# C layers in quarters of TensorE's array, and C of the next tile ahead of the z stage

### What does this kernel compute?

```python
e = stack([tbl_f[ids[:, f]] for f in range(26)], axis=1)          # 1024 x 26 x 32, float32
x1 = einsum('bik,bjk,hij->bhk', e, e, W1) + b1[None, :, None]      # h = 128
x2 = einsum('bik,bjk,hij->bhk', x1, e, W2) + b2[None, :, None]
z = sum(concatenate([x1, x2], axis=1), axis=-1)                    # 1024 x 256
h = concatenate([z, dense_ctx], axis=1)
h = maximum(h @ W_top1 + b_top1, 0)                                # 272 -> 512
h = maximum(h @ W_top2 + b_top2, 0)                                # 512 -> 256
y = h @ W_top3                                                     # 256 -> 1
```

### Which lines change?

C is made in quarters of the array: for each i, a layer takes four matmuls of 64 partitions (two samples) by up to 64 rows of C, on the two halves of the contraction and the two halves of the output rows; BD holds two columns blocks instead of four, and a bank holds 8 i of two samples. The number of copies out of PSUM and their elements per partition stay the same. Five banks serve both layers, the z and MLP accumulators share the other three. CS exists twice, one of them over Tc's place. TensorE's order becomes C layer 1 of tile t+1, mlp2 of t-1, C layer 2 of t+1, mlp3 of t-1, z and mlp1 of t, except that C of tile 7 follows z of tile 6. The linear terms move from VectorE to ScalarE, in between its copies of M, and the first six one-hots are made ahead of W1's preparation; TensorE's one-hot matmuls wait for the tables on a semaphore of their own. The store of the round trip is five transfers instead of three.

```diff
-QUAD = 4
-QUADS = NB // QUAD
+QUADS = 8
...
+C1_HALF = G1_ROWS // 2
+assert G1_ROWS == 2 * C1_HALF and C1_HALF <= 64 < 64 + C1_HALF
+C1_SINGLES = 64 + G1_PAIRS - C1_HALF
+C1_ROWS = 64 + C1_HALF
+SECOND = 19
+LOW_HALF = ROW[SECOND]
+C2_GAP = 64 - LOW_HALF
+assert 0 <= C2_GAP and G2_ROWS - LOW_HALF == 64
+C2_PAIRS = G2_PAIRS + C2_GAP
+C2_ROWS = G2_ROWS + C2_GAP
+CROW = [r + (C2_GAP if y >= SECOND else 0) for y, r in enumerate(ROW)]
+SPAN = 8
...
+HOT_AHEAD = 8
+HOT_FIRST = 6
+HOT_LAST = [5, 13]
...
-        BD = [sb("BD0", [128, NB, Q, L2])[:], sb("BD1", [128, NB, Q, L2])[:]]
+        BD = [sb("BD0", [128, NB, 2, L2])[:], sb("BD1", [128, NB, 2, L2])[:]]
         XT = [sb("XT0", [128, NB, F])[:], cut("XT", "p (i f) -> p i f", f=F)]
-        CS = sb("CS", [128, CSLOTS, TILE])
-        Tc = sb("Tc", [128, SLOTS, H])[:]
+        CS_EVEN = sb("CS_EVEN", [128, CSLOTS, TILE])
+        CS_ODD = sb("CS_ODD", [128, CSLOTS, TILE])
+        Tc = CS_ODD[:, 0:SLOTS, :]
+        CS = [CS_EVEN, CS_ODD]
...
-        pC2 = [bank("pC2a"), bank("pC2b")]
-        pC1 = [bank("pC1a"), bank("pC1b"), bank("pC1c")]
+        pC = [bank(f"pC{b}") for b in range(5)]
         pX, pY, pZ = bank("pX"), bank("pY"), bank("pZ")
-        Z = [pC1[0][:, 0:TILE], pZ[:, 0:TILE]]
-        H1 = [pX, pX, pC1[1], pC1[1]]
+        Z = [pY[:, 2 * TILE:3 * TILE], pZ[:, 0:TILE]]
+        H1 = [pX[:, 0:TILE], pX[:, TILE:2 * TILE], pZ[:, 0:TILE], pZ[:, TILE:2 * TILE]]
         H2 = [pY[:, 0:TILE], pX[:, 0:TILE]]
         Y_ROW = pY[0:1, TILE:2 * TILE]
-        def c_bank(banks, j):
-            return banks[j % len(banks)]
-        def before(banks, j):
-            return len(banks) if j >= len(banks) else QUADS + j - max(i for i in range(QUADS) if i % len(banks) == j)
+        GROUPS = 2 * QUADS
+        def c_bank(u):
+            return pC[u % len(pC)]
+        def emptied_before(t, u):
+            if u >= len(pC):
+                return GROUPS * t + u - len(pC) + 1
+            return GROUPS * (t - 1) + max(v for v in range(GROUPS) if v % len(pC) == u) + 1
...
-            def repack(t, begin=False):
-                sp.wait_ge(c1_out, QUADS * (t + 1))
-                sp.dma_start(packed.rearrange("(l r) b -> r l b", r=G1_PAIRS),
-                             CS[0:G1_PAIRS, C1_AT:C1_AT + L1 - 1, :]).then_inc(g_stored, 16)
+            def repack(t, s, begin=False):
+                if begin:
+                    sp.wait_ge(c_out, GROUPS * t + QUADS)
+                else:
+                    sp.wait_ge(z_psum, 2 * t)
+                pairs = packed.rearrange("(l r) b -> r l b", r=G1_PAIRS)
+                ones = crossed[NBF * A:N_CROSS]
+                sp.dma_start(pairs[0:C1_HALF], CS[s][0:C1_HALF, C1_AT:C1_AT + L1 - 1, :]).then_inc(g_stored, 16)
+                sp.dma_start(pairs[C1_HALF:G1_PAIRS], CS[s][64:C1_SINGLES, C1_AT:C1_AT + L1 - 1, :]
+                             ).then_inc(g_stored, 16)
                 sp.dma_start(crossed[0:NBF * A].rearrange("(l r) b -> r l b", r=A),
-                             CS[G1_PAIRS:G1_ROWS, C1_AT + A - T:C1_AT + L1 - 1, :]).then_inc(g_stored, 16)
-                sp.dma_start(crossed[NBF * A:N_CROSS], CS[0:G1_PAIRS, ONES1, :]).then_inc(g_stored, 16)
-                sp.wait_ge(g_stored, 48 * (t + 1))
-                if begin:
+                             CS[s][C1_SINGLES:C1_ROWS, C1_AT + A - T:C1_AT + L1 - 1, :]).then_inc(g_stored, 16)
+                sp.dma_start(ones[0:C1_HALF], CS[s][0:C1_HALF, ONES1, :]).then_inc(g_stored, 16)
+                sp.dma_start(ones[C1_HALF:G1_PAIRS], CS[s][64:C1_SINGLES, ONES1, :]).then_inc(g_stored, 16)
+                sp.wait_ge(g_stored, 80 * (t + 1))
...
+            one_hot(0, HOT_FIRST)
...
-                        dve.wait_ge(c2_done, QUADS * (t - 1))
+                        dve.wait_ge(c_done, GROUPS * (t - 1))
                     for q in range(Q):
                         r = slice(K * q, K * q + K)
-                        last = nc.vector.tensor_copy(BD[s][r, :, q, u:v], XT[s][r, :, u:v])
+                        last = nc.vector.tensor_copy(BD[s][r, :, q % 2, u:v], XT[s][r, :, u:v])
...
             tile(0, 0, True)
-            linear_terms()
             fold()
...
+            def linear_terms(y):
+                for u, v in parts(first(y), y + 1):
+                    r = CROW[y] + u - first(y) + (0 if group(y) == 2 else ONES1_AT)
+                    nc.scalar.copy(Tc[:, ONES2 if group(y) == 2 else S_PACK - 1, r:r + v - u],
+                                   W1s[:, at(u, y):at(v - 1, y) + 1:step_i(u)]).then_inc(linear_out, 1)
+                for u, v in parts(0, A) if y >= A else []:
+                    r = A * ((y - A) % CROSS) + u
+                    nc.scalar.copy(Tc[:, S_CROSS + (y - A) // CROSS, r:r + v - u],
+                                   W1s[:, at(u, y):at(v - 1, y) + 1:step_i(u)]).then_inc(linear_out, 1)
+            def evict(t, s, layer):
+                at_l, n_l, rows = ((C1_AT, L1, C1_ROWS), (0, L2, C2_ROWS))[layer - 1]
+                by_sample = CS[s][0:rows, at_l:at_l + n_l, :].rearrange("p l (i r q) -> p r i q l", r=2, q=Q // 2)
                 for j in range(QUADS):
-                    act.wait_ge(c1_done, QUADS * t + j + 1)
-                    nc.scalar.copy(CS[0:G1_ROWS, C1_AT:CSLOTS, Q * QUAD * j:Q * QUAD * (j + 1)].rearrange("p l b -> p b l"),
-                                   c_bank(pC1, j)[0:G1_ROWS, 0:QUAD * Q * L1].rearrange("p (b l) -> p b l", l=L1)
-                                   ).then_inc(c1_out, 1)
-                for j in range(QUADS):
-                    act.wait_ge(c2_done, QUADS * t + j + 1)
-                    nc.scalar.copy(CS[0:G2_ROWS, 0:L2, Q * QUAD * j:Q * QUAD * (j + 1)].rearrange("p l b -> p b l"),
-                                   c_bank(pC2, j)[0:G2_ROWS, 0:QUAD * Q * L2].rearrange("p (b l) -> p b l", l=L2)
-                                   ).then_inc(c2_out, 1)
+                    u = QUADS * (layer - 1) + j
+                    act.wait_ge(c_done, GROUPS * t + u + 1)
+                    nc.scalar.copy(by_sample[:, j % 2, SPAN * (j // 2):SPAN * (j // 2 + 1)],
+                                   c_bank(u)[0:rows, 0:2 * SPAN * n_l].rearrange("p (i q l) -> p i q l", q=Q // 2, l=n_l)
+                                   ).then_inc(c_out, 1)
...
+            def steady(t, s):
+                evict(t + 1, s, 1)
+                mlp2(t - 1)
+                evict(t + 1, s, 2)
+                mlp3(t - 1)
                 z_rows(t)
                 mlp1(t)
...
-            def tile(n, s, begin):
-                t = 2 * n + s
-                pe.wait_ge(bd_ready, t + 1)
+            def cube(t, s, layer, begin=False):
+                ready, at_l, n_l = ((bd_ready, T, L1), (p_ready, 0, L2))[layer - 1]
+                halves = (((0, C1_HALF), (C1_HALF, G1_ROWS)),
+                          ((G1_ROWS, G1_ROWS + 64), (G1_ROWS + LOW_HALF, PCOLS)))[layer - 1]
+                pe.wait_ge(ready, t + 1)
                 for i in range(NB):
-                    j = i // QUAD
-                    if i % QUAD == 0 and not (begin and s == 0 and j < len(pC1)):
-                        pe.wait_ge(c1_out, QUADS * t + j + 1 - before(pC1, j))
-                    at1 = Q * L1 * (i % QUAD)
-                    mm = nc.tensor.matmul(c_bank(pC1, j)[0:G1_ROWS, at1:at1 + Q * L1].rearrange("p (q l) -> p q l", l=L1),
-                                          P[s][:, i, 0:G1_ROWS], BD[s][:, i, :, T:L2], start=True, stop=True)
-                    if i % QUAD == QUAD - 1:
-                        mm.then_inc(c1_done, 1)
-                pe.wait_ge(p_ready, t + 1)
-                for i in range(NB):
-                    j = i // QUAD
-                    if i % QUAD == 0 and not (begin and s == 0 and j < len(pC2)):
-                        pe.wait_ge(c2_out, QUADS * t + j + 1 - before(pC2, j))
-                    at2 = Q * L2 * (i % QUAD)
-                    mm = nc.tensor.matmul(c_bank(pC2, j)[0:G2_ROWS, at2:at2 + Q * L2].rearrange("p (q l) -> p q l", l=L2),
-                                          P[s][:, i, G1_ROWS:PCOLS], BD[s][:, i, :, :], start=True, stop=True)
-                    if i % QUAD == QUAD - 1:
-                        mm.then_inc(c2_done, 1)
+                    u = QUADS * (layer - 1) + 2 * (i // SPAN)
+                    if i % SPAN == 0:
+                        if not (begin and u < 4):
+                            pe.wait_ge(c_out, emptied_before(t, u) if u == 0 else emptied_before(t, u + 1))
+                        pe.sem_inc(spans_begun, 1)
+                    at_i = 2 * n_l * (i % SPAN)
+                    for half, (c0, c1) in enumerate(halves):
+                        for r in range(2):
+                            rows = slice(64 * r, 64 * r + 64)
+                            mm = nc.tensor.matmul(
+                                c_bank(u + r)[64 * half:64 * half + c1 - c0, at_i:at_i + 2 * n_l
+                                              ].rearrange("p (q l) -> p q l", l=n_l),
```

(175 more changed lines are left out.)

28 lines of the change are left out of this document (12 added, 16 removed).

### What does the profiler show before the change?

One profiled execution on the slowest core, in us unless ns is written; L12 is line 12 of the kernel. 1 busy time (PEld: TensorE's weight loads), 2 busy tenths in 40 slices (PEclk: granted clock), 3 DMA queues, 4 the chain that ended last, 5 costly groups with the idle time before them and its releaser, 6 DMA issues.

```text
span 293.0 us, 6152 instructions
## 1 busy us (share of the span) xinstructions
PE 258.0 (88%) x2313; PEld 221.3 (76%) x2313; DVE 165.7 (57%) x697; ACT 148.9 (51%) x242; POOL 179.6 (61%) x182
## 2 busy tenths in 40 slices
PE   0099999895058999999999999999999999999997
PEld 0043334495058998999899899989998998999895
DVE  0398746999999997963467255907390936000000
ACT  8603326696024188238706832880595178238703
POOL 5777777777877377777777777777777760000000
PEclk9999999999558999999999999999999999999999
DMA  5893010032031004312600430061044004201400
GB/s 91 227 265 123 13 15 12 13 69 47 9 97 16 4 16 112 91 13 60 145 13 16 100 102 13 17 168 28 12 90 111 13 13 105 70 0 39 135 0 1
DMA packets 28965, 18.19 MB, mean 62 GB/s; under 512 B 4108, under 2 KB 27520, under 8 KB 28949
## 3 DMA queue, kind: packets, MB, share of 16 engines
q1 hardware_dynamic: 23316, 15.08, 19.4%
q0 software_dynamic: 5632, 2.89, 6.5%
HBM read 12.84 MB, written 5.12 MB: 61 GB/s over the span
## 4 chain that ended last, share of the span: by engine, by line
PE 73%; DVE 12%; ACT 8%; DMA 3%; issue 2%; SPq 1%; DVEq 0%
PE pZ L667 21%; PE pC2a L661 10%; ACT CS L555 7%; PE pX L671 5%; PE pC1b L651 4%; PE pC1a L651 4%; PE pC1b L671 4%; DMA cols<-in_vectors 3%; PE pY L635 3%; PE pZ L635 3%; PE pY L714 3%; PE pC1c L651 3%; PE pX L714 2%; PE pC2b L661 2%; DVE P L486 2%
## 5 line engine op out<-in xcount | busy, mean ns | idle before, releaser
L344 POOL DMA_INDIRECT E<-in_tbl,ids_now x132 | 133.8, 1014 | 45.3 <-issue 39.9
L344 POOL DMA_INDIRECT E<-in_tbl,ids_all x44 | 45.1, 1024 | 15.1 <-issue 13.1
L667 PE MATMUL pZ<-CS,arena 124*128 124x128 f32 x416 | 48.6, 277 | 0.0
L667 PEld LDWEIGHTS pZ<-CS,arena 124*128 124x128 f32 x416 | 47.1, 192 | 1.0
L555 ACT COPY CS<-pC2a 124x432 f32<-124x432 f32 x32 | 29.0, 906 | 9.6 <-PE pC2a L661 9.6
L486 DVE TENSOR_TENSOR P<-XT 128x32 f32<-128x32 f32 (+6 forms) x104 | 33.3, 394 | 0.1
L486 DVE TENSOR_TENSOR arena<-arena 128x32 f32<-128x32 f32 (+6 forms) x104 | 33.2, 392 | 0.1
L563 ACT ACTIVATE arena<-pC1a,kb 128x128 f32<-128x128 f32 x8 | 2.9, 367 | 58.1 <-PE pC1a L667 58.1
L555 ACT COPY CS<-pC2b 124x432 f32<-124x432 f32 x32 | 29.1, 910 | 0.0
L382 DVE TENSOR_SCALAR P<-CS,row_no 125x1024 f32<-125x1024 int16 x32 | 22.1, 750 | 3.6 <-issue 3.6
L469 DVE STREAM_TRANSPOSE arena<-E 128x320 f32<-128x320 f32 (+1 forms) x12 | 7.5, 626 | 28.8 <-DMA E<-in_tbl,ids_now 28.6
(11 more groups left out here) (109 smaller groups left out, 470.7 us busy)
## 6 DMA issues: line engine op xcount, KB each, us to landing
packed<-CS SPq DMA_DIRECT2D x8, 510.0 KB
arena<-packed SPq DMA_DIRECT2D x8, 448.0 KB
E<-in_tbl,ids_now POOLq DMA_INDIRECT x132, 2.5
A<-in_w_top SPq DMA_DIRECT2D x2, 512.0 KB
CS<-in_hot_ids SPq DMA_DIRECT2D x4, 250.0 KB
W2T<-in_cw SPq DMA_DIRECT2D x2, 448.0 KB, 14.4
W2T<-in_cw SPq DMA_DIRECT2D x2, 384.0 KB, 11.8
E<-in_tbl,ids_all POOLq DMA_INDIRECT x44, 3.6
```

The source lines that it names most:

```text
L344: nc.gpsimd.indirect_dma_start(out=E[:, s, f - HOT, :], out_offset=None, in_=tables[f], in_offset=bass.IndirectOffsetOnAxis(ap=i.bitcast(U ...
L667: return nc.tensor.matmul(Z[d], TW[0:moving.shape[0], slot, :], moving, **flags)
```

### What were the times without the change?

| | before |
|---|---|
| device time, median of 3 | 294.42 us |
| device time of the profiled execution | 294.85 us |
| its span in the profile | 293.0 us |
| mean granted clock of TensorE in it | 0.971 |
| busy: PE, PEld, DVE, ACT, POOL | 258.0, 221.3, 165.7, 148.9, 179.6 us |
| share of the chain that ended last: PE, DVE, ACT, DMA | 73, 12, 8, 3% |
| C of tile 6 on PE, first to last matmul | 237.14 to 249.71 us |
| first matmul of C of tile 7 | 263.61 us |
| PE's z stage of tile 0 begins (chain) | 91.68 us |

### What was expected?

TensorE set the end, but gathers hold tile 6's C until about 211 us; one period (24), the rest of tile 6 (15) and a last tile (30) make 280, with 1.5 outside about 281 us, range 269 to 297.

### What happened to the run time?

New time over old: 1.306, so slower.

The changed kernel takes 384.12 us (median of 4 runs, 383.98 to 385.96), the kernel before 294.44 us beside it: 1.306 times as long, 95% interval 1.300 to 1.311, or 89.7 us more. That is outside the range of the prediction, on the other side.

The account below looks back on a forecast made before the run.

Parts of the forecast that it names:

- That TensorE set the end before, and GpSimd's gathers ran ahead, at 27.5 us a tile: Kernel before: TensorE takes 26.4 us a tile; GpSimd's 22 gathers take about 27.5, done at 240.7; after, near 236.
- That quarters run side by side, as the column strips of the one-hots do: C on TensorE: quarters overlap like the four column strips, whose 16 passes of 256 columns took 1.00 us.
- That the period falls from 26.4 to 24 or 24.5 us, paced by ScalarE's copies: Each tile: copies stay 12.6 us and pace C; MLP between layers and copies under z shorten the period to 24 to 24.5.
- That the start gains 6 us: Before tile 0: linear terms off VectorE (3.7 us) and earlier one-hots start z at about 85 instead of 91.7 us.
- That a last tile which nothing overlaps costs 30 us: Tile 7 at the end: its C and z run without overlap, 30 us, of which 15.3 from the start of z.
- The other side, passes one behind another, near 365 us: C on TensorE: smaller passes and weight loads serialize, 10 us more in each of 8 tiles; chance of slower 0.17.
- That gaps which lower the granted clock cost some 3 us a tile at most: C on TensorE: idle gaps lower the granted clock, costing less than serialized passes, some 3 us a tile.

### Why was the prediction wrong?

**The main cause of the 89.7 us is the store of layer 1 of C to DRAM.** Its 60 pair rows went out in one transfer before; with C in halves of the array they lie on partitions 0 to 36 and 64 to 86 and go out as 37 and 23 rows. Each of these was served by about one DMA engine (mean share of 16 engines 0.07 at 22 GB/s, where it was 0.54 at 129 GB/s), so the trip's stores took 27 to 28 us to the first load instead of 5.0, and TensorE waited 61.7 us for what came back. With the same rows sent as 32, 5, 16 and 7, nothing else touched, the changed kernel took 315.2 us instead of 384.1; with the cut at 37 put alone into the kernel before, that took 420.8 us instead of 294.7. Stores begun before the z stage of the tile before was done, but still of 37 and 23 rows, gave back only 20 us (363.7 us). Cut at 48 rows instead of 37 the stores were quick as well, and the kernel still took 383.7 us, since its quarters of 48 and 26 rows took 71 ns a pass: a new cost in the place of the old one. With 40 and 34 rows it took 320.0 us. By the Trainium skill, "DMA: Bandwidth & Descriptors", section on why a DMA increments its semaphore by 16, a transfer issued from SyncE runs on the largest number of DMA engines up to 16 that divides the size of the slowest dimension on both of its sides: 15 for 60 rows, 1 for 37 and for 23. By that rule, the traces of all cuts agree: 60, 48 with 12, 40 with 20, and 32, 5, 16, 7 were quick, 37 with 23 was not.

**The second cause, 20.4 us, is TensorE pausing in C, at fixed distances in its own instructions.** With the stores mended the kernel was still at 315.2 us against 294.7, and 33.9 us of idle time stood in 24 gaps, up to 2.9 us long. That is more than the whole difference: TensorE was busy for 12.4 us less than before (245.6 against 258.0 us), which the quarters brought even at a mean granted clock of 0.913 against 0.971. 33.9 less 12.4 makes 21.5 us, and the span was 21.0 us longer. With C made in two row halves (two matmuls for an i instead of four, half the instructions) the gaps went and the time was 297.4 us. The gaps lie 256 instructions of TensorE apart, or a multiple of it, whether these belong to C or to the MLP, and each ends 1.2 to 1.5 us after 16 KB of the instruction queue have landed; one gap of 2.8 us, at the loop's jump back, stands at another distance. That queue moved 44 packets with 0.72 MB in the changed kernel, 20 with 0.33 MB with row halves, 10 with 0.16 MB before, about 16 KB a packet. By the Trainium skill, "Runtime: NRT & Kernel Launch", section on instruction fetch, code comes in blocks of 16 KiB with 256 instructions; the spacing of the gaps agrees. The same section calls the cost of crossing from one block to the next mostly hidden; here a crossing cost up to 2.9 us. Spacing and landings together say that TensorE stood until its own code had arrived. Whether the number of instructions or their rate (some 9 ns each) brings it there is open: the run that removed the gaps also made a pass of layer 2 three times as slow. The granted clock was lower too, 0.84 from 132 to 220 us against 1.00 with row halves, and its share of the 20.4 us was not taken apart.

Step by step:

- **That TensorE set the end before, and GpSimd's gathers ran ahead, at 27.5 us a tile.** Right; after the change the gathers ended at 238.7 us (240.7 before), far from a limit. The forecast for that end was 236.
- **That quarters run side by side, as the column strips of the one-hots do.** Right: 17.5 ns a pass, 0.14 us for an i of layer 2, where the full array needed 0.23.
- **That the period falls from 26.4 to 24 or 24.5 us, paced by ScalarE's copies.** This is the step that failed. It summed what TensorE and ScalarE do in a period and left out the third path, the trip through DRAM, whose store the diff made five transfers instead of three. Period measured: 36.3 us; with the stores cut 27.6; with the gaps gone too, in two row halves, 25.8. Below 25 no kernel came. An estimate from two measured numbers, the 315.2 us with the stores cut less the 33.9 us of pauses, gives about 281 us. That is the predicted number by another sum, and no run shows it.
- **That the start gains 6 us.** Mis-sized: the z stage of tile 0 began at 87.6 instead of 91.7 us, 4.1 us. The linear terms off VectorE came through; TensorE's one-hot passes began at 13.7 instead of 14.7 us and no sooner, since they waited for the tables to land.
- **That a last tile which nothing overlaps costs 30 us.** Somewhat low: with the stores cut, C of tile 7 began at 279.5 of a span of 314.0, 34.5 us with its gaps; with two row halves 261.3 of 294.8, 33.5 us.
- **The other side, passes one behind another, near 365 us.** Its price lay near the measured 384, by luck: its mechanism did not happen. A rival that hits the time for the wrong reason is no half success; the condition it named (C twice as long) is refuted by the 17.5 ns.
- **That gaps which lower the granted clock cost some 3 us a tile at most.** The mean fell from 0.971 to 0.844, and to 0.913 with the stores cut. Each of the six waits for the trip of 3 to 19 us was followed by passes at the lower level: four passes of z took 1.22 us right after such a wait and 0.61 us where there was none. No run took the clock alone, but with the slow stores the same 5385 passes kept TensorE busy for 258.2 us and with the stores cut for 245.6 us. These 12.6 us, with the 61.7 us of waits and 7.0 us less of pauses, make 67.3 of the 68.0 us between the two spans. Read as the price of the clock, 12.6 us is 1.6 us a tile, under the 3 us that were set, and it came with the waits.

What is left of the gain? The kernel with two row halves keeps the new order, the second CS and the start; there all these waits are gone, and the time is 1.009 times that of before: a period shorter by 0.7 us and a start earlier by 4 us, against C of tiles 1 and 2 back to back at a granted clock of 0.84 (100 to 132 us; the kernel before had 1.00 there) and a z stage of tile 6 with no C beside it. How much each of these gives back was not taken apart.

### What carries over to other kernels?

When a change moves data to other partitions, look at every transfer that reads it: count the rows of its outer dimension and factor the number; 60 rows sent as 37 and 23 took 27 us to the first load instead of 5. In a pipeline with a round trip, the period is the longest of all loops, so price the trip even if it was hidden before, from first store to first use. And before cutting passes into quarters, count instructions as well as columns: 512 small passes a tile ran at 17.5 ns, and TensorE then paused for 33.9 us in all, more than the 12.4 us of busy time that they had saved.

### What did the runs show of the hardware?

- A store from SyncE of 37 or 23 rows of 17 pieces of 512 B moved 23 GB/s, and the queue stood in the next issue (12.9 and 9.1 us). That these stand for the store ahead is read from the sizes: the 12.9 us follow the issue of 314.5 KB and the 9.1 us that of 195.5 KB, and the line that shows the 9.1 us, 14 single rows, took 0.5 to 1.3 us when the stores ahead of it were quick. Here the long issue was a sign of the transfer ahead, not of the one named in the line.
- Four quarters of 64 by 64 ran at 17.5 ns a pass of 54 columns; two row halves of 64 by 124 at 55 ns, no faster for an i than the full array.
- Quarters of 48 and 26 rows side by side took 71 ns a pass at the lower clock level (61 ns over another tile at a mean granted clock of 0.68: 256 passes in 15.67 us), quarters of 40 and 34 rows 15.6 ns at 1.00.
- TensorE paused for up to 2.9 us at distances of 256 of its instructions, or a multiple, when they came at some 9 ns each, and went on 1.2 to 1.5 us after 16 KB of the instruction queue had landed.
